# Two of eight query blocks of a batch turned by VectorE and through memory instead of by TensorE

### Which function is being tuned?

```python
def xattn(q, k, v, Wq, Wk, Wv, Wo, bo, g):          # q = layernorm(x), k = v = ctx
    qh = einsum('bcn,oc->bon', q, Wq).reshape(b, 8, 64, -1)
    kh = einsum('bcn,oc->bon', k, Wk).reshape(b, 8, 64, -1)
    vh = einsum('bcn,oc->bon', v, Wv).reshape(b, 8, 64, -1)
    qh = softmax(qh, axis=-2) * SCALE
    kh = softmax(kh, axis=-1)
    context = einsum('bhdn,bhen->bhde', kh, vh)
    out = einsum('bhde,bhdn->bhen', context, qh).reshape(b, 512, -1)
    out = einsum('bcn,oc->bon', out, Wo) + bo[None, :, None]
    norm = maximum(sqrt(sum(out * out, axis=1, keepdims=True)), 1e-12)
    return out / norm * g * sqrt(128)

def ffn(x, weight_q4, weight_scale, bias):           # weights dequantized, 1024 x 1024
    return einsum('bsi,oi->bso', x, w) + bias

x = x + xattn(layernorm(x), ctx, ctx, ...)
x = x + ffn(layernorm(x), ...)
```

### What was edited?

The fourth query block of each half (blocks 3 and 7, both in slot 3 of `qs`) is no longer turned by TensorE. VectorE turns it in place in 32x32 blocks, four transfers write the blocks to a buffer in memory, four read them back into slot 3 with the blocks in place, ScalarE takes the high part from there and GpSimd, not VectorE, the low part. The order of the banks and the lists of all engines, start and end included, are laid out anew; of the lists the diff below shows the loop's for TensorE, the transfer queue and GpSimd. The numbers of the semaphore waits follow from six turned blocks instead of eight.

```diff
+    qd_d = nc.dram_tensor("q_blocks", (32, 4 * HID), F32, kind="Internal").ap()
...
-PER = {"qT": 8, "kT": 8, "sl": 0, "xl": 0}
+PER = {"qT": 6, "kT": 8, "sl": 0, "xl": 0}
...
+                def qd_store(half, d):
+                    if live(t, d):
+                        sp.wait_ge(q_turned, nth(2, t, d, half + 1))
+                        for a in range(4):
+                            sp.dma_start(qd_d.rearrange("i (m a j) -> a i m j", a=4, j=32)[a],
+                                         qs[32 * a:32 * a + 32, 3, :].rearrange("i (m j) -> i m j", j=32)).then_inc(qd_out, 16)
+                def qd_load(half, d):
+                    if live(t, d):
+                        sp.wait_ge(qd_out, nth(128, t, d, 64 * half + 64))
+                        for b in range(4):
+                            sp.dma_start(qs[32 * b:32 * b + 32, 3, :].rearrange("i (k c) -> i k c", k=JC),
+                                         qd_d.rearrange("i (k b c) -> b i k c", k=JC, b=4)[b]).then_inc(qd_in, 16)
...
-                    rn_store(-2); rn_load(-2); xs_store(-2); xs_load(-2); ld_ct(1); ld_xa(1); ss_store(-1)
-                    store(-3); ld_bias(-2); ss_load(-1); ld_c(2); ld_xr(-1)
+                    rn_store(-2); rn_load(-2); qd_store(1, -1); qd_load(1, -1); xs_store(-2); ld_ct(1)
+                    store(-3); xs_load(-2); ld_bias(-2); ld_xa(1); ss_store(-1); qd_store(0, 0); ss_load(-1)
+                    ld_c(2); qd_load(0, 0); ld_xr(-1)
...
                 def out_half(half, d):
                     if live(t, d):
-                        pe.wait_ge(taken["qT"], nth(8, t, d, 4 * half + 4))
+                        pe.wait_ge(taken["qT"], nth(6, t, d, 3 * half + 3))
+                        pe.wait_ge(q3_lo_done, nth(2, t, d, half + 1))
...
-                    m_part(1, 3, 0); q_log(4, 0); turn_q(0, 0); out_half(1, -1); a_part(0); q_log(5, 0)
-                    turn_q(1, 0); k_log(0, 1); q_log(6, 0); ffn(0, -2); ffn(1, -2); turn_q(2, 0); ffn(2, -2)
-                    k_log(1, 1); ffn(3, -2); ffn(4, -2); ffn(5, -2); turn_k(0, 0, 1); turn_k(0, 1, 1)
-                    ffn(6, -2); ffn(7, -2); q_log(7, 0); turn_q(3, 0); turn_k(1, 0, 1); k_log(2, 1)
-                    turn_k(1, 1, 1); ffn(8, -2); turn_q(4, 0); ffn(9, -2); m_part(0, 0, 1); ffn(10, -2)
-                    m_part(0, 1, 1); m_part(0, 2, 1); k_log(3, 1); m_part(0, 3, 1); turn_k(2, 0, 1)
-                    turn_k(2, 1, 1); ffn(11, -2); ffn(12, -2); ffn(13, -2); turn_q(5, 0); ffn(14, -2)
-                    ffn(15, -2); turn_k(3, 0, 1); q_log(0, 1); q_log(1, 1); turn_k(3, 1, 1); out_half(0, 0)
-                    turn_q(6, 0); q_log(2, 1); turn_q(7, 0); m_part(1, 0, 1); m_part(1, 1, 1); q_log(3, 1)
-                    m_part(1, 2, 1)
+                    m_part(1, 3, 0); turn_q(0, 0); turn_q(1, 0); out_half(1, -1); a_part(0); turn_q(2, 0)
+                    q_log(4, 0); k_log(0, 1); q_log(5, 0); q_log(6, 0); ffn(0, -2); ffn(1, -2); q_log(7, 0)
+                    k_log(1, 1); turn_k(0, 0, 1); turn_k(0, 1, 1); ffn(2, -2); ffn(3, -2); ffn(4, -2)
+                    turn_k(1, 0, 1); k_log(2, 1); turn_k(1, 1, 1); ffn(5, -2); ffn(6, -2); ffn(7, -2)
+                    turn_q(4, 0); m_part(0, 0, 1); turn_k(2, 0, 1); m_part(0, 1, 1); k_log(3, 1)
+                    m_part(0, 2, 1); m_part(0, 3, 1); ffn(8, -2); turn_k(2, 1, 1); ffn(9, -2); q_log(0, 1)
+                    ffn(10, -2); ffn(11, -2); turn_q(5, 0); ffn(12, -2); ffn(13, -2); q_log(1, 1)
+                    turn_k(3, 0, 1); out_half(0, 0); ffn(14, -2); turn_k(3, 1, 1); ffn(15, -2); turn_q(6, 0)
+                    q_log(2, 1); q_log(3, 1); m_part(1, 0, 1); m_part(1, 1, 1); m_part(1, 2, 1)
...
+                def hi_q3(half, d):
+                    if live(t, d):
+                        act.wait_ge(qd_in, nth(128, t, d, 64 * half + 64))
+                        wait(act, out_ready, 2, t, d - 1, half + 1)
+                        nc.scalar.copy(qT_hi[:, half, :, 3 * P:4 * P],
+                                       qs[:, 3, :].rearrange("p (j n) -> p j n", j=JC)).then_inc(q3_hi_done, 1)
...
                 def q_less(i, d):
...
-                        wait(dve, turned["qT"], 8, t, d, i - 3)
+                        if i % 4 == 3:
+                            wait(dve, q3_lo_done, 2, t, d, i // 4)
+                        else:
+                            wait(dve, turned["qT"], 6, t, d, i - 2 - i // 4)
...
+                def blocks_q(half, d):
+                    if live(t, d):
+                        dve.wait_ge(q_scaled, nth(8, t, d, 4 * half + 4))
+                        nc.vector.transpose(qs[:, 3, :], qs[:, 3, :]).then_inc(q_turned, 1)
...
+                def lo_q3(half, d):
+                    if live(t, d):
+                        pool.wait_ge(q3_hi_done, nth(2, t, d, half + 1))
+                        nc.gpsimd.tensor_tensor(qT_lo[:, half, :, 3 * P:4 * P], qs[:, 3, :].rearrange("p (j n) -> p j n", j=JC),
+                                                qT_hi[:, half, :, 3 * P:4 * P], ALU.subtract).then_inc(q3_lo_done, 1)
...
-                    lo_xn(1, 0); scale_q(0, 0); scale_q(1, 0); lo_x(0, -2); scale_q(2, 0); lo_x(1, -2)
-                    lo_ct(1); scale_q(3, 0); lo_a(0); add_bias(-2); one_over(-1); deviate1(1); scale_q(4, 0)
-                    scale_q(5, 0); lo_xn(0, 1); add_x1(-1); deviate2(-1); scale_q(6, 0); scale_q(7, 0)
-                    lo_c(2)
+                    scale_q(0, 0); scale_q(1, 0); lo_xn(1, 0); scale_q(2, 0); scale_q(3, 0); lo_ct(1)
+                    lo_x(0, -2); add_bias(-2); lo_x(1, -2); one_over(-1); deviate1(1); scale_q(4, 0)
+                    lo_q3(0, 0); add_x1(-1); scale_q(5, 0); lo_xn(0, 1); scale_q(6, 0); scale_q(7, 0); lo_a(0)
+                    deviate2(-1); lo_c(2); lo_q3(1, 0)
```

More of the change, by code:

```diff
@@ L40 @@
         ("kT", 0, 0), ("kT", 1, 0), ("kT", 2, 0), ("kT", 3, 0), ("kT", 4, 0), ("kT", 5, 0), ("kT", 6, 0),
[7 rows of a table removed]
[7 rows of a table added]
     1: (
[1 row of a table removed]
+),
     2: (
@@ L369, in iteration @@
                 elif isinstance(t, int) and t == 0:
[L370 to L374, removed]
+                    ld_wk(); ld_step(); ld_c0(); ld_small(); ld_wq(); ld_wo(); ld_pair(0); ld_wv(); ld_x0()
+                    ld_pair(1); ld_pair(2); ld_ct(0); ld_pair(3); ld_c(1); ld_xa(1); ld_pair(4); ld_pair(5)
+                    ld_ct(1); qd_store(0, 0); ld_pair(6); qd_load(0, 0); ld_c(2); ld_pair(7); qd_store(1, 0)
+                    ld_xa(2); qd_load(1, 0); ld_ct(2); ss_store(0); ss_load(0); ld_bias(0); qd_store(0, 1)
+                    ld_xr(0); rn_store(0); qd_load(0, 1); ld_c(3); rn_load(0); qd_store(1, 1); ld_xa(3)
+                    qd_load(1, 1); ld_ct(3); xs_store(0); xs_load(0); qd_store(0, 2); ss_store(1); ld_xr(1)
+                    ss_load(1)
                 elif isinstance(t, int) and t == 1:
@@ L377, in iteration @@
                 elif isinstance(t, int) and t == 2:
-                    ld_xr(-1)
+                    qd_load(0, 0)
                 elif isinstance(t, int) and t == B - 1:
@@ L568, in iteration @@
                 elif isinstance(t, int) and t == 0:
[L569 to L573, removed]
@@ L594, in iteration @@
[L594 to L597, removed]
+                    warm(6, 0); k_log(0, 0); products(); warm(5, 0); turn_k(0, 0, 0); k_log(1, 0)
@@ new lines, in iteration @@
+                    spread_scale(1); turn_k(0, 1, 0); warm(7, 0); k_log(2, 0); turn_k(1, 0, 0)
+                    spread_scale(2); turn_k(1, 1, 0); q_log(0, 0); q_log(1, 0); warm(3, 0); turn_k(2, 0, 0)
+                    k_log(3, 0); q_log(2, 0); m_part(0, 0, 0); m_part(0, 1, 0); m_part(0, 2, 0)
+                    m_part(0, 3, 0); q_log(3, 0); turn_k(2, 1, 0); spread_scale(3); q_log(4, 0)
+                    turn_k(3, 0, 0); turn_k(3, 1, 0); warm(5, 1); spread_scale(4); m_part(1, 0, 0)
+                    m_part(1, 1, 0); m_part(1, 2, 0); m_part(1, 3, 0); warm(3, 1); a_part(0); q_log(5, 0)
@@ new lines, in iteration @@
+                    turn_q(0, 0); k_log(0, 1); turn_q(1, 0); spread_scale(5); q_log(6, 0); warm(6, 0)
+                    turn_k(0, 0, 1); turn_k(0, 1, 1); k_log(1, 1); q_log(7, 0); warm(8, 0); k_log(2, 1)
+                    turn_k(1, 0, 1); turn_k(1, 1, 1); spread_scale(6); warm(4, 0); turn_q(2, 0); k_log(3, 1)
+                    turn_q(4, 0); m_part(0, 0, 1); m_part(0, 1, 1); turn_k(2, 0, 1); m_part(0, 2, 1)
+                    m_part(0, 3, 1); spread_scale(7); q_log(0, 1); turn_q(5, 0); q_log(1, 1); turn_k(2, 1, 1)
@@ new lines, in iteration @@
+                    q_log(2, 1); turn_k(3, 0, 1); out_half(0, 0); turn_k(3, 1, 1); turn_q(6, 0); q_log(3, 1)
+                    m_part(1, 0, 1); m_part(1, 1, 1); m_part(1, 2, 1); m_part(1, 3, 1); q_log(4, 1)
+                    out_half(1, 0); turn_q(0, 1); a_part(1); k_log(0, 2); q_log(5, 1); turn_k(0, 0, 2)
```

(133 more changed lines are left out.)

207 lines of the change are left out of this document (51 added, 156 removed), and 15 rows, old and new, of the table T_EDGE.

### What does the profiler show before the change?

One profiled execution on the slowest core, in us unless ns is written; L12 is line 12 of the kernel. 1 busy time (PEld: TensorE's weight loads), 2 busy tenths in 40 slices (PEclk: granted clock), 3 DMA queues, 4 the chain that ended last, 5 costly groups with the idle time before them and its releaser, 6 DMA issues.

```text
span 1444.2 us, 27227 instructions
## 1 busy us (share of the span) xinstructions
PE 1408.2 (98%) x8358; PEld 1161.9 (80%) x8358; DVE 1271.9 (88%) x2130; ACT 924.4 (64%) x1597; POOL 925.8 (64%) x852
## 2 busy tenths in 40 slices
PE   8989999999999999999999999999999999999988
PEld 6767788888888887888888888888888888888866
DVE  7998889998989898989999989899989999988962
ACT  6766666666676666676666676766666766666632
POOL 4766657666656766666766666766666766665742
PEclk9999999999999999999999999999999999999999
DMA  4214333344332344332344333344333334433322
GB/s 135 74 60 117 100 88 91 117 131 128 105 96 79 116 131 129 103 102 76 113 131 131 103 102 85 108 127 131 114 100 83 106 122 131 117 110 83 110 71 94
DMA packets 235666, 153.44 MB, mean 106 GB/s; under 512 B 144092, under 2 KB 209752, under 8 KB 235640
## 3 DMA queue, kind: packets, MB, share of 16 engines
q1 hardware_dynamic: 235640, 153.12, 36.3%
HBM read 119.80 MB, written 33.28 MB: 106 GB/s over the span
## 4 chain that ended last, share of the span: by engine, by line
PE 63%; DVE 20%; issue 10%; DMA 3%; ACT 3%; SPq 1%; POOL 0%; DVEq 0%; ACTq 0%; POOLq 0%
PE tb L411 10%; PE ob L240 7%; PE ob L242 7%; PE ob L241 7%; PE yb L240 4%; PE yb L241 4%; PE yb L242 4%; PE ql L240 3%; DVE qT_lo L867 3%; PE kl L240 3%; DVE qs L849 3%; PE ql L241 3%; PE ql L242 3%; PE kl L242 2%; PE kl L241 2%
## 5 line engine op out<-in xcount | busy, mean ns | idle before, releaser
L1107 POOL TENSOR_TENSOR qs<-qs,q_rz 128x512 f32<-128x512 f32 x256 | 266.7, 1047 | 320.8 <-DVE q_rz L861 320.5
L666 ACT CAST kT_hi<-tb 128x512 fp32r<-128x512 f32 x256 | 147.4, 590 | 168.6 <-PE tb L411 166.5
L240 PE MATMUL yb<-wT_hi,xT_hi 128*128 128x512 f32 x504 | 215.0, 427 | 2.1 <-DVE x1b L972 1.4
L856 DVE TENSOR_REDUCE q_rz<-qs 128x8 f32<-128x512 f32 x256 | 170.4, 676 | 46.3 <-ACT qs L650 46.3
L879 DVE TENSOR_TENSOR kT_lo<-tb,kT_hi 128x512 fp32r<-128x512 f32 x256 | 172.4, 684 | 40.5 <-ACT kT_hi L666 37.8
L242 PE MATMUL yb<-wT_hi,xT_lo 128*128 128x512 f32 x504 | 199.1, 395 | 0.0
L241 PE MATMUL yb<-wT_lo,xT_hi 128*128 128x512 f32 x504 | 198.9, 395 | 0.0
L867 DVE TENSOR_TENSOR qT_lo<-tb,qT_hi 128x512 fp32r<-128x512 f32 x256 | 172.6, 675 | 17.8 <-ACT qT_hi L644 17.8
L650 ACT ACTIVATE qs<-qs 128x512 f32<-128x512 f32 x256 | 159.9, 636 | 33.4 <-DVE qs L849 33.4
L849 DVE TENSOR_TENSOR qs<-ql,q_max 128x512 f32<-128x512 f32 x256 | 173.8, 680 | 4.4
L644 ACT CAST qT_hi<-tb 128x512 fp32r<-128x512 f32 x256 | 150.0, 587 | 41.5 <-PE tb L411 41.4
(11 more groups left out here) (128 smaller groups left out, 3565.0 us busy)
## 6 DMA issues: line engine op xcount, KB each, us to landing
cx<-in_ctx_dram SPq DMA_DIRECT2D x32, 512.0 KB, 4.2
xa<-in_x_dram SPq DMA_DIRECT2D x32, 512.0 KB, 4.7
cx<-in_ctx_t_dram SPq DMA_DIRECT2D x32, 512.0 KB, 4.1
xr<-in_x_dram SPq DMA_DIRECT2D x32, 512.0 KB, 3.3
x1b<-in_f_bias_dram SPq DMA_DIRECT2D x32, 512.0 KB, 3.7
nrm<-rn_rows SPq DMA_DIRECT2D x31, 512.0 KB, 3.5
x_blocks<-nrm SPq DMA_DIRECT2D x124, 128.0 KB, 3.3
nrm<-x_blocks SPq DMA_DIRECT2D x124, 128.0 KB, 3.0
```

The lines of the kernel that those rows point to most:

```text
L240: pe.matmul(dst, w_hi, m_hi, start=start, stop=False)
L856: nc.vector.tensor_reduce(q_rz[:, i % 4, :], heads(qs[:, i % 4, :]), AX_X, ALU.add).then_inc(q_sum_done, 1)
L1107: nc.gpsimd.tensor_tensor(v, v, q_rz[:, i % 4, :].unsqueeze(2).to_broadcast([P, HEADS, DH]), ALU.mult).then_inc(q_scaled, 1)
```

### How long did it take before?

| | |
|---|---|
| time, median of three runs | 1448.23 us |
| profiled execution: its own time, its span | 1445.88 us, 1444.2 us |
| granted TensorE clock, mean of the span | 0.998 |
| busy from 600 to 956 us: TensorE, VectorE, ScalarE, GpSimd | 353.96, 323.33, 234.09, 237.34 us |
| chain that ended last, shares of the span | PE 63%, DVE 20%, issue 10%, DMA 3%, ACT 3% |
| hardware-dynamic DMA queue | 235640 packets, 153.12 MB, 36.3% of 16 engines |

### Did it help?

The kernel now needs 4.9% more time.

The kernel takes 1520.57 us after the change (median of four runs, 1516.51 to 1521.64) against 1448.07 us for the kernel before beside it: a ratio of 1.049, 95% interval 1.0463 to 1.0517. It is 72.5 us slower. The forecast was 1422 us.

The account below looks back on a forecast made before the run. The prediction took TensorE to bound the kernel: 1448 us less 28 us of removed query turns gives 1420 us, plus 2 us for waits on VectorE makes 1422 us. The range was 1407 to 1438 us.

Parts of the forecast that it names:

- TensorE bounds the kernel and loses 0.87 us of work a batch: TensorE's stream, busy 98% of the span: two of eight query turns a batch removed, 0.87 us, over 32 batches 28 us.
- VectorE's load falls a little, GpSimd takes 2.6 us more a batch: Each batch: VectorE's load falls by about 0.1 us; GpSimd, busy for 64%, gains two subtractions of 1.29 us each.
- A block's trip takes 6.3 us longer, inside 21 us, after which its slot is wanted again; that leaves room: Query block's transfers: landings after 3.3 and 3.0 us lengthen its trip by some 6.3 us, inside a 21 us half batch.
- The strongest way to slower: Transfer queue: block's load waits behind others, batch loses 1.1 us, saves 0.87 us; about 1455 us; slower by over 0.3%: 0.10.
- The gain is the work removed: Whole kernel: removing transposes from TensorE's stream, which has almost no gaps, gains their full 28 us, 1448 to 1420 us.

### Why was the prediction wrong?

The main cause of the measured outcome is the transfer queue. The eight transfers with which a query block goes to memory and back are issued in order on the one queue that carries everything else, and they hold it for 6.7 us; the trip of x1's blocks (their own store and load) and the load of the transposed context, which stand behind them in the list, come late, ScalarE stands at them, and TensorE behind ScalarE. With that hold alone, on data that nobody waits for, the kernel took 1518.30 us (ratio 1.0444 to the kernel before); with no such transfers 1443.59 us (0.9933). After the change it was 1520.57 us (1.049). The block's own late return is a second, shorter path: with x1's store and load as one transfer each, x1's trip no longer held the kernel up, GpSimd's standing at the block did, and it took 1487.52 us (1.024).

None of these trial kernels brings all its blocks to their places; their times say what the waits cost, and not that a kernel with right results reaches them.

Point by point:

- *TensorE bounds the kernel and loses 0.87 us of work a batch.* Right. Where the waits were taken away (one transfer for each store and load, and ScalarE's copy of the sums ahead of its copy of x1), a batch took 42.20 us, 0.85 us less than the 43.05 us of the kernel before, and the whole 1424.54 us (ratio 0.9798). The work removed is worth the 28 us forecast once nothing else waits. The exchange was not tried on the kernel before; there TensorE was busy for 353.96 of 356 us, so little was left for it to gain.
- *VectorE's load falls a little, GpSimd takes 2.6 us more a batch.* Nearly right: VectorE's turn takes 0.71 us, not 0.62 us; GpSimd's subtraction 1.29 us, as taken. Neither bounds the kernel by its work; GpSimd's standing at the block is another matter, as said above.
- *A block's trip takes 6.3 us longer, inside 21 us, after which its slot is wanted again; that leaves room.* This is the step that failed. It counted the landings (3.3 and 3.0 us; they took 2.2 and 2.3 us) but put the issues at nothing: eight to a block at 0.63 to 0.65 us are 5.1 us of the queue, 10.2 us a batch. From the end of VectorE's turn to ScalarE's start on the block it was 8.4 us (703.80 to 712.23 us). And it held the trip against the wrong limit, the 21 us until the slot is wanted again; what had no such room was the next in the queue, x1's trip, and GpSimd, which stood 44.7 us in 356 us at the block (29.8 us with no such transfers). In the trace before, ScalarE already waited for x1's load in 7 of 8 batches, 0.3 us at a time:

```profile
ACT xT_hi L757 <- DMA nrm<-x_blocks: 2.1, 7, 0.6
```

  A wait as short as this in nearly every batch suggests that the arrival was just in time, with no room for a delay.
- *The strongest way to slower: the queue holds a block's load behind other transfers, about 1455 us.* The queue was the right place; the direction was mostly wrong, and the size was. The block's load was not held behind other transfers: it was issued as soon as its store had landed, and the others waited for the block. The subtraction did stand at the block, but for the block's own issues and landings. A batch became 2.31 us longer although 0.87 us of work was saved, so the waits cost 3.2 us where 1.1 us was put down.
- *The gain is the work removed.* Not even without the transfers: 1443.59 us is about 9 us better than the kernel before beside it, not 28 us. In the new lists, as in those before, ScalarE's copy of the sums of squares stands behind its copy of x1, and TensorE's first key product waits for it. New is that the queue has the output's store, which waits for VectorE, ahead of x1's load: without the query transfers, x1's load starts 6.5 us after its store, against 5.6 us before. Exchanging ScalarE's two copies, with one transfer for each store and load, took the time from 1442.40 to 1424.54 us.

How much hold is free can be read from the steps: 3.6 us (one transfer each) and 4.4 us (eight small ones) cost no more than none (42.84, 42.77 and 42.84 us a batch); 6.7 us cost 45.34 to 45.36 us. That the step lies between 4.4 and 6.7 us is measured; where in it was not tried. With 4.4 us the queue still stood 0.2 us a batch until x1's blocks were turned, so x1's store starts late from about 4.6 us on; this is an estimate, and whether the time rises from there at once is not shown.

The Trainium skill's page DMA: Bandwidth & Descriptors, in Rules for kernel authors, advises to coalesce many small transfers into one large one. For two transfers to disjoint partition halves it advises one 128-partition transfer. In time this case agrees for the query blocks (1442.40 us with one transfer against 1520.57 us with four over a quarter of the partitions each), though the one transfer left the blocks out of place. For x1 it agrees only in part: one transfer instead of four gained some 33 us while the queue was the limit, but each landed later (5.3 and 5.5 us instead of 3.3 and 4.2 us). The Trainium skill's page Perfetto Trace Analysis, in DMA Instruction — HWDGE (DVE, Sync), says that an issue's span in the profile leaves out the movement of the data. The rows agree: the last issue of the query block's store ends in the timeline at 706.43 us, and the load, which waits for the landing, starts at 708.03 us.

### What carries over to other kernels?

Work moved from a busy engine to transfers can be paid a second time on the queue that issues them, as here: add up issue time and the standing for a landing, and hold it against the slack of whatever is issued next, not only against the slack of the data itself. One look at the queue's own timeline before the change (what stands behind the new transfers, and who waits for that) would have told more here than the DMA engines' share of busy time. And an in-order list carries a late arrival on to every later entry: put what the critical engine needs ahead of what may be late.

### What did the runs show of the hardware that was not expected?

- Four issues in a row of 32 partitions with 16 packets of 128 bytes each took 2.61 us, 0.65 us each; one issue of 128 partitions with the same packets in all took 0.38 us. With one packet per partition, four took 1.71 us.
- Behind x1's store as one transfer (512 KB in packets of 128 bytes, itself issued in 0.60 us) the next issue took 3.20 us instead of 0.57 us.
- A tenth of the DMA engines' time more (38.4% to 49.8% of the span) cost nothing by itself (42.84 us a batch with either).
